# Projection stage with on-chip transposes, and the ternary weights shared between GpSimd and ScalarE

### What does this kernel compute?

```python
# x: (4, 4096, 1024); wqkv: (1024, 3072); wo: (1024, 1024)
# w_gate, w_up: (4096, 1024); w_down: (1024, 4096)
def attn(x):                                  # 16 heads of 64, causal
    qkv = einsum('bsh,hf->bsf', x, wqkv).reshape(b, s, 3, 16, 64)
    q, k, v = qkv[:, :, 0], qkv[:, :, 1], qkv[:, :, 2]
    q, k = rope_alternate(q, pos), rope_alternate(k, pos)
    logits = einsum('bqhd,bkhd->bhqk', q / sqrt(64), k)
    ctx = einsum('bhqk,bkhd->bqhd', softmax(logits + causal), v)
    return einsum('bsf,fh->bsh', ctx.reshape(b, s, 1024), wo)

def weight_quant(w):                          # ternary
    scale = 1.0 / clip(mean(abs(w)), 1e-05)
    return clip(round(w * scale), -1, 1) / scale
def act_quant(x):
    scale = 127.0 / clip(max(abs(x), axis=-1), 1e-05)
    return clip(round(x * scale), -128, 127) / scale
def bitlinear(x, w):
    return einsum('bsi,oi->bso', act_quant(x), weight_quant(w))
def ffn(x):
    return bitlinear(silu(bitlinear(x, w_gate)) * bitlinear(x, w_up), w_down)

x = x + layernorm(attn(layernorm(x)))
x = x + layernorm(ffn(layernorm(x)))
```

### What does the change do?

Projection: the DMA transposes of `xn` are replaced by TensorE transposes into PSUM, which ScalarE copies into `xT`. The projection weights arrive as float32 slices, each contiguous in a partition, over the sync queue, and VectorE casts them to bf16 (before, GpSimd's queue cast them while loading). The rotation takes two VectorE multiplies of 1024 columns instead of four of 512. ScalarE sums only the gate matrix in this stage, in 16 pieces.

Attention: ScalarE sums the up and down matrices in 64 pieces of 1024 columns between the exponentials of steps 3 to 255; a small matmul in each of two places of the maxima gives the two means. VectorE splits the maxima itself. GpSimd makes the 64 pieces of gate and up; for the 32 of down, ScalarE makes two Sign passes and GpSimd adds them (the factor is halved elsewhere). ScalarE's pieces share one buffer, `wsg`. The causal masks are products of step matrices on 64 rows; `pT` has four buffers instead of three, and two steps' weighted sums are issued together after every second step's scores.

```diff
-NABS = 48
-NW = 96
+NABS = 16
+NSUM = 64
 NF = 8
+NM = 4
+NPT = 4
...
+SUM_STEP = {3 + 4 * k: k for k in range(NSUM)}
+SUM_LOAD = {5 + 4 * k: k + 1 for k in range(NSUM)}
+SIGN_LOW = {275 + 9 * k: k for k in range(32)}
+SIGN_HIGH = {279 + 9 * k: k for k in range(32)}
+SIGN_LOAD = {280 + 9 * k: k + 1 for k in range(31)}
+MEAN_EVENT = [next(k for k in range(EVENT_UPTO[x], NE) if EVENTS[k][2] == 1)
+              for x in (134, 262)]
...
-        def turn_x(n):
-            c, r = n // 4, n % 4
-            e.wait_ge(s_xn, n + 1)
-            if c >= 2 and r == 0:
-                e.wait_ge(t_kq, kq_end(c - 2))
-                e.wait_ge(t_v, 4 * (c - 1))
-            e.dma_start_transpose(
-                bass.AP(xT, (c % 2) * 4096 + r * 128,
-                        [[8192, 128], [512, 8], [1, 128]]),
-                xn[:, (n % 2) * 1024:(n % 2 + 1) * 1024]
...
+        def load_wc(w_h, m, j):
+            e.dma_start(stage[m % 4], w_h.ap()[:, j * 2048:(j + 1) * 2048]
+                        ).then_inc(d_wc[m % 4], 16)
...
-                mt[:, (n % 2) * 256:(n % 2 + 1) * 256]
+                mt[:, (n % NM) * 128:(n % NM + 1) * 128].bitcast(BF16)
...
         def ternary(m):
             wi, r = divmod(m, 32)
-            t = wst[:, (m % 3) * 1024:(m % 3 + 1) * 1024]
-            e.wait_ge(d_w[m % 3], 16 * (m // 3 + 1))
-            e.tensor_scalar(wpn[:, 0:1024], t, wscl[:, wi:wi + 1], 0.5,
-                            ALU.mult, ALU.is_gt)
-            e.tensor_scalar(wpn[:, 1024:2048], t, wscl[:, wi:wi + 1], -0.5,
-                            ALU.mult, ALU.is_lt)
-            e.drain()
-            e.tensor_tensor(w_q[wi][:, r * 1024:(r + 1) * 1024],
-                            wpn[:, 0:1024], wpn[:, 1024:2048],
+            t = wst[:, (m % 2) * 1024:(m % 2 + 1) * 1024]
+            q = w_q[wi][:, r * 1024:(r + 1) * 1024]
+            e.wait_ge(d_w[m % 2], 16 * (m // 2 + 1))
+            e.tensor_scalar(wpn[:, 0:1024], t, wthr[:, wi:wi + 1], None,
+                            ALU.is_gt)
+            e.tensor_scalar(wpn[:, 1024:2048], t, wthr[:, 2 + wi:3 + wi],
+                            None, ALU.is_lt)
+            e.drain()
+            if m + 2 < 64:
+                load_w(m + 2)
+            e.tensor_tensor(q, wpn[:, 0:1024], wpn[:, 1024:2048],
                             ALU.subtract, saturate=False)
             e.drain().then_inc(g_w, 1)
-            if m + 3 < NW:
-                load_w(m + 3)
-
-        def split_maxima(n):
-            a, b = (n % 2) * 256, (n % 4) * 4
-            hi = bass.AP(mt, a, [[512, 128], [128, 2], [64, 2]])
-            lo = bass.AP(mt, a + 1, [[512, 128], [128, 2], [64, 2]])
-            src = bass.AP(nm, b, [[16, 128], [2, 2], [1, 2]])
-            e.wait_ge(v_nm, n + 1)
-            if n >= 2:
-                e.wait_ge(d_fold[(n - 2) % NF], 16 * ((n - 2) // NF + 1))
-            e.tensor_copy(hi, src)
-            e.drain()
-            e.tensor_tensor(lo, src, hi, ALU.subtract)
-            e.drain().then_inc(g_mt, 1)
+
+        def add_signs(r):
+            q = wdS[:, r * 1024:(r + 1) * 1024]
+            e.wait_ge(s_lo, r + 1)
+            e.wait_ge(s_hi, r + 1)
+            e.tensor_tensor(q, q, sgn[:], ALU.add,
+                            saturate=False).then_inc(g_sg, 1)
 
...
             if x in CTX_STEP:
                 normalize(CTX_STEP[x])
...
+            if x - 8 in SIGN_HIGH:
+                add_signs(SIGN_HIGH[x - 8])
...
+            if m < 64 and x * 64 >= m * NX:
+                if m == 32:
+                    e.wait_ge(v_thr, 2)
                 ternary(m)
                 m += 1
...
+        def place_x(n):
+            c, r = n // 4, n % 4
+            e.wait_ge(t_tp, n + 1)
+            e.activation(
+                bass.AP(xT, (c % 2) * 4096 + r * 128,
+                        [[8192, 128], [512, 8], [1, 128]]),
+                tp[:, (n % 2) * 1024:(n % 2 + 1) * 1024].rearrange(
+                    "p (k t) -> p k t", k=8), AF.Copy).then_inc(s_xt, 1)
...
+        def load_summed(r):
+            if r > 0:
+                e.wait_ge(s_sum, r)
+            wi, q = min(1 + r // 32, 2), r % 32
+            src = w_in[wi].ap().rearrange("(a p) f -> p a f", p=128)
+            piece = src[:, q // 4, (q % 4) * 1024:(q % 4 + 1) * 1024] \
+                if wi == 1 else src[:, q, :]
+            e.dma_start(wsg[:], piece).then_inc(d_ws, 16)
+
+        def sum_piece(r):
+            e.wait_ge(d_ws, 16 * (r + 1))
+            e.activation(wsg[:], wsg[:], AF.Abs,
+                         accum_out=wsum[:, NABS + r:NABS + r + 1])
+            e.drain().then_inc(s_sum, 1)
+
+        def load_signed(r):
+            e.wait_ge(s_hi, r)
+            e.dma_start(wsg[:], w_in[2].ap().rearrange(
+                "(a p) f -> p a f", p=128)[:, r, :]).then_inc(d_ws, 16)
+
+        def sign_low(r):
+            e.wait_ge(d_ws, 16 * (NSUM + r + 1))
+            if r == 0:
+                e.wait_ge(v_thr, 3)
+            e.activation(wdS[:, r * 1024:(r + 1) * 1024], wsg[:], AF.Sign,
+                         bias=cc[:, 2:3], scale=wscl[:, 2:3],
+                         saturate=False
+                         ).then_inc(s_lo, 1)
+
+        def sign_high(r):
+            if r >= 1:
+                e.wait_ge(g_sg, r)
+            e.activation(sgn[:], wsg[:], AF.Sign, bias=cc[:, 3:4], scale=wscl[:, 2:3],
+                         saturate=False
+                         ).then_inc(s_hi, 1)
+
         e.wait_ge(g_mt0, 1)
+        load_summed(0)
         for x in range(NX):
             hp, u, i = STEPS[x]
-            pa, pb = (x % 2) * 1024, (x % 3) * 1024
+            pa, pb = (x % 2) * 1024, (x % NPT) * 1024
             n = hp * 8 + u
...
-            if n > 0 and x == FIRST_STEP[n]:
+            if n > 0 and x == FIRST_STEP[n] + 1:
                 evacuate(e, n - 1)
+            if x in SUM_STEP:
+                sum_piece(SUM_STEP[x])
+            if x in SUM_LOAD:
+                load_summed(SUM_LOAD[x])
+            if x in SIGN_LOW:
+                sign_low(SIGN_LOW[x])
+            if x in SIGN_HIGH:
+                sign_high(SIGN_HIGH[x])
+            if x in SIGN_LOAD:
+                load_signed(SIGN_LOAD[x])
...
-            e.tensor_tensor(rt[:, t:t + 512], f, cs, ALU.mult)
-            e.tensor_tensor(rt[:, t + 512:t + 1024], s_, sn, ALU.mult)
-            e.tensor_tensor(rt[:, t + 1024:t + 1536], s_, cs, ALU.mult)
-            e.tensor_tensor(rt[:, t + 1536:t + 2048], f, sn, ALU.mult)
+            e.tensor_tensor(rt[:, t:t + 1024], kqp[:, b:b + 1024],
+                            tab[:, o:o + 1024], ALU.mult)
+            e.tensor_tensor(rt[:, t + 1024:t + 2048], kqp[:, b:b + 1024],
+                            tab[:, o + 512:o + 1536], ALU.mult)
             e.drain().then_inc(v_kq, 1)
...
+        def cast(m):
+            dst = (wkS, wvS, wqS)[m // 4]
+            e.wait_ge(d_wc[m % 4], 16 * (m // 4 + 1))
+            e.tensor_copy(dst[:, (m % 4) * 2048:(m % 4 + 1) * 2048],
+                          stage[m % 4]).then_inc(v_wc, 1)
...
-                if m >= 4:
-                    e.wait_ge(g_mt, m - 3)
+                if m >= NM:
+                    e.wait_ge(d_fold[(m - NM) % NF], 16 * ((m - NM) // NF + 1))
                 e.drain()
+                slot = bass.AP(mt, (m % NM) * 128,
+                               [[NM * 128, 128], [64, 2], [32, 2]])
+                halves = mt[:, (m % NM) * 128:(m % NM + 1) * 128
+                            ].bitcast(BF16).rearrange(
+                                "p (s a c) -> p s a c", s=2, a=2)
                 e.reduce_max(
-                    nm[:, (m % 4) * 4:(m % 4 + 1) * 4],
-                    bass.AP(pm, (m % 2) * 32, [[64, 128], [8, 4],
+                    slot,
+                    bass.AP(pm, (m % 2) * 32, [[64, 128], [16, 2], [8, 2],
                                                [1, ncol]]),
-                    axis=AX, negate=True).then_inc(v_nm, 1)
+                    axis=AX, negate=True)
+                e.drain()
+                e.tensor_tensor(halves[:, :, :, 0], slot, halves[:, :, :, 1],
+                                ALU.subtract).then_inc(v_nm, 1)
...
+        def turn_x(n):
+            e.wait_ge(s_xn, n + 1)
+            if n >= 2:
+                e.wait_ge(s_xt, n - 1)
+            for kk in range(8):
+                a, b = (n % 2) * 1024 + kk * 128, (n % 2) * 1024 + kk * 128
+                i = e.transpose(tp[:, a:a + 128], xn[:, b:b + 128],
+                                steps[:, 1280:1408])
+            i.then_inc(t_tp, 1)
...
+        for c in range(2, NCH):
+            e.wait_ge(s_xt, 4 * (c + 1))
             for j in range(4):
                 project_kq(c, j, False)
+                if c + 1 < NCH:
+                    turn_x(4 * (c + 1) + j)
                 project_v(c, j)
...
+            if k in MEAN_EVENT:
+                wi = 1 + MEAN_EVENT.index(k)
+                e.wait_ge(v_acc, 1 + wi)
```

(261 more changed lines are left out.)

222 lines of the change are left out of this document (109 added, 113 removed).

### Where does the old version spend its time?

The page is one execution under the profiler, slowest core; times in us unless marked ns, Lnnn a source line. Parts: engine busy times, 40 slices in busy tenths (PEclk is TensorE's granted clock), DMA queues, the critical chain, the costliest instruction groups (busy, mean ns, idle before and its releaser), DMA issues.

```text
span 2726.0 us, 41837 instructions; the slowest of 8 cores (2686.4 to 2726.0 us)
## 1 busy us (share of the span) xinstructions
PE 2024.6 (74%) x14594; PEld 936.7 (34%) x14594; DVE 1375.3 (50%) x1942; ACT 921.3 (34%) x996; POOL 1239.7 (45%) x847
## 2 busy tenths in 40 slices
PE   0876678867467467657576576688699999999997
PEld 0332233323233233223233232344344444444443
DVE  1654455745345345435444454467356555564653
ACT  0343344434234234334344343355322212112121
POOL 1343334587877887877877878820000000000000
PEclk9988888878779788779778788898899999999998
DMA  9799988112212212212213122120122222222121
GB/s 156 234 223 227 236 250 261 60 41 82 65 49 76 65 48 76 65 43 81 64 44 97 49 71 76 42 54 17 53 51 51 66 51 51 55 62 55 51 43 39
DMA packets 224884, 237.14 MB, mean 87 GB/s; under 512 B 160926, under 2 KB 191518, under 8 KB 215838
## 3 DMA queue, kind: packets, MB, share of 16 engines
q1 hardware_dynamic: 194588, 125.41, 18.7%
q0 software_dynamic: 23184, 58.73, 8.4%
q10 hardware_dynamic: 6912, 50.33, 5.9%
HBM read 175.47 MB, written 33.78 MB: 77 GB/s over the span
## 4 chain that ended last, share of the span: by engine, by line
PE 28%; POOLq 24%; POOL 14%; issue 13%; DMA 8%; DVEq 5%; DVE 5%; ACT 1%; ACTq 1%; SPq 0%
POOLq L668 13%; POOL wpn L666 12%; PE lp L1341 9%; PE dp L1355 8%; POOLq L672 7%; PE kqp L1156 3%; DMA xT<-xn 3%; DMA wab<-wgt 2%; PE cp L1326 2%; DVEq L1032 1%; PE vp L1171 1%; POOLq L697 1%; PE mp L1213 1%; POOLq L685 1%; DMA wab<-wut 1%
## 5 line engine op out<-in xcount | busy, mean ns | idle before, releaser
L811 ACT ACTIVATE pT<-st 128x1024 bf16<-128x1024 f32 x512 | 521.1, 1025 | 717.0 <-PE st L1259 652.9
L1248 PE MATMUL st<-fold,ones 64*128 64x512 bf16 (+1 forms) x1152 | 273.2, 403 | 416.9 <-DMA fold<-mt 416.4
L952 DVE TENSOR_REDUCE pm<-mp 128x2 f32<-128x1024 f32 (+2 forms) x384 | 438.0, 1141 | 244.6 <-PE mp L1213 173.1
L957 DVE TENSOR_REDUCE pm<-mp 128x1 f32<-128x512 f32 (+1 forms) x384 | 262.2, 683 | 406.9 <-PE mp L1213 286.3
L664 POOL TENSOR_SCALAR wpn<-wst,wscl 128x1024 bf16<-128x1024 f32 x96 | 356.3, 3711 | 17.2 <-issue 15.3
L666 POOL TENSOR_SCALAR wpn<-wst,wscl 128x1024 bf16<-128x1024 f32 x96 | 355.0, 3698 | 0.0
L1213 PE MATMUL mp<-kS,qS 64*128 64x512 bf16 (+3 forms) x1280 | 307.4, 377 | 48.0 <-DVE pm L952 32.6
L726 POOL TENSOR_SCALAR rs<-mv 128x1 f32<-128x1 f32 x32 | 7.0, 218 | 656.5 <-DVE mv L1007 656.5
L1259 PE MATMUL st<-qS,kS 64*128 64x256 bf16 (+1 forms) x2304 | 272.6, 284 | 0.0
L1341 PE MATMUL lp<-wgS,xqT 128*128 128x512 fp8e4 x1024 | 244.6, 382 | 36.9 <-DVE hbuf L1073 30.2
L1156 PE MATMUL kqp<-xT,wkS 128*128 128x512 bf16 x512 | 131.0, 415 | 165.2 <-DMA xT<-xn 165.2
(11 more groups left out here) (123 smaller groups left out, 2401.1 us busy)
## 6 DMA issues: line engine op xcount, KB each, us to landing
xin<-x SPq DMA_DIRECT2D x32, 512.0 KB, 8.2
wab<-wgt ACTq DMA_DIRECT2D x16, 1024.0 KB, 9.2
wab<-wut ACTq DMA_DIRECT2D x16, 1024.0 KB, 9.5
wab<-wdt ACTq DMA_DIRECT2D x16, 1024.0 KB, 7.8
wst<-wgt POOLq DMA_DIRECT2D x32, 512.0 KB, 4.5
wst<-wut POOLq DMA_DIRECT2D x32, 512.0 KB, 4.4
wst<-wdt POOLq DMA_DIRECT2D x32, 512.0 KB, 4.3
kt<-ro SPq DMA_DIRECT2D x32, 256.0 KB, 8.1
```

Of the source, the lines that this page charges most:

```text
L811: e.activation(pT[:, pb:pb + 1024], st[:, pa:pa + 1024], AF.Exp, scale=0.125).then_inc(s_exp, 1)
L952: e.reduce_max(bass.AP(pm, po, [[64, 128], [8, 2]]), bass.AP(mp, 0, [[1536, 128], [512, 2], [1, wid]]), axis=AX).then_inc(v_mx, 1)
L957: e.reduce_max(pm[:, po:po + 1], mp[:, 1024:1024 + wid], axis=AX).then_inc(v_mx, 1)
L1248: e.matmul(st[:, pa + a * 512:pa + a * 512 + 2 * w], ones2[lo:hi, :], bass.AP(fold, lo * NF * 256 + f0, [[NF * 256, 64], [0, 2], [1, w]]), ...
```

### What were the times without the change?

| what | value |
|---|---|
| time, median of 3 | 2742.15 us (2730.05 to 2757.96) |
| profiled execution, slowest core | 2726.0 us (cores: 2686.4 to 2726.0) |
| PE busy | 2024.6 us (74%) |
| DVE busy | 1375.3 us (50%) |
| POOL busy | 1239.7 us (45%) |
| ACT busy | 921.3 us (34%) |
| DMA | 237.14 MB, mean 87 GB/s |

### What happened to the run time?

New time over old: 0.798, so faster.

The changed kernel takes 2186.25 us (median of 4 runs, 2183.36 to 2193.13), the kernel before beside it 2750.06 us (2730.05 to 2777.1). The ratio is 0.798, with a 95% interval of 0.794 to 0.802: it takes 20% less time. The profiled execution has a span of 2184.8 us on the slowest core.

A forecast was written before the change was run, and what follows sets the result against it. Bounds named: DMA traffic and waits for transposes in the projections, GpSimd's pace in attention; FFN unchanged. 365 + 1020 + 796 = 2181 us of span, with 16 us to measured time 2197; predicted 2200 us, between 2110 and 2330.

The forecast's parts named there:

- Attention stage: forecast 1020 us: Attention stage, 470 to 1930 us before: GpSimd sets the pace; without splits and a third of pieces, 1020 us against 1460.
- the stretch in which GpSimd had almost finished: Attention stage before, 1780 to 1840 us: 37 steps in 60 us, 1.62 us each; 576 steps would take 934 us.
- the 85 us: Attention stage: added for ScalarE's 128 passes, some waits for its single buffer and exponentials delayed now and then.
- ScalarE's 128 added passes: Attention stage: ScalarE gains 128 passes of about 1.1 us each, part of the 85 us added.
- the strongest way to a slower kernel: Attention stage: 96 ScalarE loads each stall 9.2 us, 883 us in all; time about 2780 us; chance of slower 0.02.
- GpSimd's piece was taken as 12.5 us: Attention stage: GpSimd's work falls to about 64 x 12.5 + 32 x 2.5 + 30 = 910 us, just below 934.
- Projection stage: forecast 365 us: Up to 470 us before: 280 matmuls, 20 transposes, 50 before first product, 15 at end; 105 us saved.
- The forecast put the first product at 50 us: Projection stage: an estimated 50 us pass until the first product, one term of the 365 us.
- 300 us were forecast: Projection stage: 280 us for the projection matmuls and an estimated 20 us for the new transposes.
- 280 us were forecast: Projection stage: 1280 projection matmuls at the query product's rate, 55.9 us for 256, take 280 us.
- the 91% DMA share: Projection stage before: DMA engines 91% busy, TensorE waits 165.2 us for transposed activations, other engines under half busy.
- FFN stage: forecast unchanged: FFN stage: keeps its 796 us.

### Why the prediction held, and where its terms were off

**The main cause.** GpSimd's program in the attention stage set the pace of the whole stage: 96 pieces of ternary weights of 11.0 us each and, between them in program order, the 64 splits that every step's logits need. The change took the splits off that engine and a third of the pieces. With GpSimd's program alone put back, and everything else of the change kept, the kernel took 2620.3 us instead of 2186, and the stage 1428.8 us against 1427.5 us before and 993 us after. The other parts of the change, all kept there, did not shorten that stage while GpSimd's program stood; whether the 993 us need them was not tried.

**How the two parts share it.** From the kernel before, moving the splits alone shortened the stage by 247 us, to 1181 us; the engine was then filled by its pieces, and TensorE still waited 200.2 us for folded maxima, whose DMA queue waited for a normalization behind those pieces. With everything changed but all 96 pieces on GpSimd the stage took 1141 us, and with a third of them moved to ScalarE 993 us, 148 us less. The 40 us between 1181 and 1141 us were not taken apart: the two kernels differ in where the pieces lie along the steps, in the comparisons and in all other parts of the attention stage. The parts are not additive: in the changed kernel, putting the splits back alone cost 42 us of time and putting all pieces back alone 139 us, but GpSimd's whole program 434 us. An engine with room hides what a full one passes on: in the kernel before GpSimd went through its 96 pieces in 1274 us from the first to the last, and in 1073 us without the splits, so that 201 of the 247 us are their own time on a full engine.

**Attention stage: forecast 1020 us, measured 1023 us.** The marks are those that gave 1460 us before: 16 us behind the start of the last key product and 1.5 us behind the start of the last weighted sum, here 365 and 1388 us. The way was right: the pace of the stretch in which GpSimd had almost finished, 1.62 us per step with TensorE 97% busy at the granted clock 1.00, comes close to that of the whole stage, 993 / 576 = 1.72 us per step with TensorE 81% busy at 0.94. That the sum fits so well is in part luck: the 85 us that the forecast set on top of 576 such steps (934 us) were an allowance that no row gives in full, and the stage took 89 us more than 934.

Of the terms behind it, ScalarE's 128 added passes took 67.5 + 12.2 + 39.5 + 39.4 = 158.6 us, where 128 times 1.1 us is 141 us. ScalarE's waits for its single buffer, which the forecast named as the strongest way to a slower kernel, with 9.2 us a load, were 29.6 + 25.7 + 9.3 = 64.6 us over 96 loads, which landed in 4.1 us in the median; so that way had no footing. GpSimd's piece was taken as 12.5 us, for which no row was named. With all 96 pieces kept on GpSimd in the changed kernel one began every 12.1 us, normalizations included, and in the kernel before with only the splits moved every 11.3 us. The comparisons had become shorter, 2.85 us instead of 3.71 us with one operation instead of two, but GpSimd stood 246.1 us ahead of them instead of 17.2 us. The changed program issues its next load just ahead of the short subtraction and not ahead of the comparisons, and a drain after such an issue was seen to hold GpSimd for 3.9 us (shown below); no run moved that issue alone.

ScalarE's passes needed no reloading of tables (groups of the stretch from 370 to 1380 us):

```profile
L899 ACT ACT_TABLE_LOAD x1 | 1.3, 1283 | 35.0 <-PE st L1472 35.0
```

This one load serves exponentials, absolute values, signs and copies in turn. The Trainium skill, "ScalarE: Activation LUTs", section "Table sets: the hidden batching unit", says that cheap functions such as copy, identity and abs sit in every set; the trace agrees for the copies and the absolute values, and shows the same for the signs beside the exponential.

**Projection stage: forecast 365 us, a saving of 105 us; measured 107 us.** The sum is right through two errors that cancel. The forecast put the first product at 50 us; it came at 25.0 us. Before, it had come at 78.9 us, and GpSimd had stood for 40.5 us ahead of its first statistics, after issuing the eight casting weight loads; now the weights come over the sync queue, and GpSimd issues none of them. With only the DMA transposes put back into the changed kernel the first product came at 36.5 us, so most of the earlier start is not the transposes'. In return the products and transposes took 324 us from first to last where 300 us were forecast: TensorE was busy for 298.5 us with the products, where 280 us were forecast, and for 21.9 us with the transposes, where it was 20 us.

**What bounded it.** The forecast named the 91% DMA share and the transposes together and did not share the saving out between them. With two thirds of the sums left out of the kernel before, and nothing else changed, the first weighted sum came 67 us sooner, at 434.4 us, and the transposes landed in 3.2 us instead of 6.7 us in the median: those sums are worth 67 of the 107 us by themselves. How much of it is their traffic and how much ScalarE's passes and its 74.7 us of waits for their loads, was not taken apart. The transposes, the new way of the weights and the shorter rotation gave the other 40 us together. With the DMA transposes put back into the changed kernel, where those sums are already gone, the time rose by 79 us and the first weighted sum came 62 us later, more than these 40 us; there ScalarE stood 188.9 us for tiles that transposes were still reading, against 5.4 us in the kernel before. What the transposes, or the late start, cost in the kernel before by themselves was not measured.

The Trainium skill, "Advanced Engine Details and Errata", section "X-Bar Transpose (TRN2)", says that transpose DMAs are as fast as regular ones. The trace agrees: the same 256 KB took 3.2 us in the median with two thirds of the sums left out of the kernel before and 6.7 us with all of them, and the regular 256 KB stores of the keys beside them took 3.3 and 8.1 us. The 256 TensorE transposes that replaced them were busy for 21.9 us in all.

**FFN stage: forecast unchanged.** From its first product to the end it took 767.2 us before and 767.9 us after.

### What carries over to other kernels?

When an engine off the main path does bulk work and also a small step that the main path needs, look at its program order and at what holds it between its instructions, not only at its busy share (77% here, on an engine that was full): move the small step to another engine first, and then see whether the bulk alone fills it. The pace that the main path reaches in the stretch where that engine has finished was a good forecast of the whole stage without it, 6% short. A part put back into the changed kernel does not tell what it cost in the old one, where its surroundings differ: measure it from both sides.

### What was not expected of the hardware?

- GpSimd's comparison of 128x1024 float32 values took 3.71 us with two operations and 2.85 us with one.
- After a DMA issue on GpSimd's queue, a drain stood for 3.90 us. In the kernel before (timeline; start, us, engine, line, operation, idle before) the two parts of one split of 0.21 us each are held 3.9 us apart by it:

```profile
707.61 0.60 POOL L657 DMA_DIRECT2D wst<-wgt  x1 [0.59 <-issue]
708.22 0.21 POOL L684 CAST mt<-nm 128x4 bf16<-128x4 f32 x1
712.33 0.21 POOL L686 TENSOR_TENSOR mt<-nm,mt 128x4 bf16<-128x4 f32 x1 [3.90 <-issue]
```

So a split cost 4.3 us there, and only 0.4 us of it is work. Over the attention stage 48 of the 64 splits met such a wait (waits, 480 to 1850 us; us in total, times, longest):

```profile
POOL mt L686 <- issue: 177.8, 48, 9.3
```
